# Attention's step on one Trainium2 core: the queries' projection ahead of the first outputs, the second outputs between the last tile's two halves of scores

## The chip, the cores and the metric

The kernel runs on one core of one Trainium2 chip. The metric is the device time of one execution in microseconds (us). The compute engines are TensorE (PE; its weight loads are listed apart as PEld), VectorE (DVE), ScalarE (ACT) and GpSimd (POOL). SyncE (SP) issues the transfers (DMA). TensorE writes its results to the banks of PSUM, and VectorE and ScalarE read them there. Each engine works through its own instructions in order; across engines the order is kept by semaphores, and `wait_ge(s, n)` holds an engine until semaphore `s` has reached `n`.

## The reference

The input x is 2048 tokens by 256 features. Four layers follow each other: softmax attention, a mixture of experts, a linear attention, and the same mixture of experts again. Each is added to the residual. The change touches the first layer only, which cut to its core is:

```python
h = layernorm(x)
q = h @ wq + bq                      # likewise k and v; 16 heads of 128 features
scores = einsum('bqhd,bkhd->bhqk', q, k) / sqrt(128)
attn = softmax(scores)               # over all 2048 keys
out = einsum('bhqk,bkhd->bqhd', attn, v)
x = x + out @ wo + bo
```

## The kernel before

**Steps.** `attention_stage` runs 64 steps: 16 heads, and for each head 4 blocks of 512 queries (`TB` = 512; `b` in the code is the block). Steps are numbered n, counted within a pair of heads by m. The first pair of heads and the last are unrolled, and the six between them are one hardware loop (`run`, L328). Each engine has a function `step` of its own, called once per step; the order of the calls in it is the order of the work on that engine. Nothing else plans the order.

**Precision.** Every operand is split in a high and a low part (`Kh`/`Kl`, `Qh`/`Ql`, `Vh`/`Vl`, `Oh`/`Ol`, `WOh`/`WOl`), and every product is three matmuls: high by high, high by low, low by high. Projections, scores and values take f16 parts, the outputs take f32 (fp32r) parts.

**One step.** A block of 512 queries is four tiles of 128 queries, t = 0 to 3. For each tile `score(n, t, half, ...)` (L462) makes the scores against 2048 keys in two halves of 1024 keys, 6 matmuls of 512 columns each. The front half lies in `front[t % 2]` (two PSUM buffers), the back half in `back` (one buffer for all tiles). So the back half of a tile has to wait until ScalarE has read the back half of the tile before: L466, on `exps_ready`. VectorE takes the largest score of each half (`maximum`, L720), negates the larger (`negate`), ScalarE makes the exponentials of both halves (`exponentials`, L625) and then their high part (`exps_hi`), VectorE (tiles 2 and 3) or POOL (tiles 0 and 1) the low part. SP's queue turns both parts by DMA (`turn`, L372), and two steps later they are multiplied by the values.

**What else TensorE does in a step.** Between the scores it makes, for other steps: the projection of values (V), of the next queries (Q) and of the next head's keys (K), each 6 matmuls of 512 columns into the one bank `mbank` (named `a_proj` in the trace); the product of the turned exponentials and the values, 48 matmuls in three pieces, into the bank `obank` (`a_out`); and the output projection `outputs` (L484) of the step two back. The latter is done in two parts of two tiles each, of 6 matmuls of 256 columns (L489), and both parts write the same bank `obank`. VectorE multiplies each by the inverse row sums and adds it to the residual (`add_first`, `add_second`, L769). So the second outputs wait until the first are added (`ya_added`), and the next values product waits until the second are added (`yb_added`, L510).

**The one projection bank.** `mbank` is read twice after each projection: by ScalarE for the high part (L606, L615, L619) and by VectorE for the low part (L702, L707). TensorE's projection of keys comes after that of queries and waits for `q_lo`, which `queries_lo` (L705) raises (L571).

**The order in TensorE's step around the change** (L547 to L577): front and back scores of tile 2; first outputs; projection of the next queries; second outputs; front and back scores of tile 3; projection of keys; first piece of the values product. **On VectorE** (L796 to L812): the two maxima of tile 2 and `negate`; `add_first`; `add_second`; `queries_lo`; the two maxima of tile 3 and `negate`; `keys_lo`; `exps_lo` of tile 2. **On ScalarE** (L673 to L683): exponentials of tile 2, `queries_hi`, `exps_hi` of tile 2, `keys_hi`, exponentials of tile 3.

Outputs exist from step 2 on (`has_rest`), that is in 62 steps. Queries are projected in all but the last step, keys in all but the last four.

Of the kernel before, what the change touches and what calls it, by code (L numbers as in the profile page):

```python
# [225 lines left out]
def attention_stage(nc, S, x_in, ident_in, wqkv_codes, wqkv_scales, wo_codes, wo_scales, bo):  # L226
# [13 lines left out]
    with ExitStack() as ctx:  # L240
# [39 lines left out]
        obank = ctx.enter_context(nc.psum_tensor("a_out", [P, TB], FP32))  # L280
# [5 lines left out]
        ya_made, yb_made = sem("ya_made"), sem("yb_made")  # L286
# [161 lines left out]
        def _(pe):  # L448
# [35 lines left out]
            def outputs(bank, a, ho, made):  # L484

                for i in range(2):
                    cols = slice((a + i) * P, (a + i + 1) * P)
                    for k, (o, w) in enumerate(((Oh, WOh), (Oh, WOl), (Ol, WOh))):
                        mm = pe.matmul(bank[:, i * DM:(i + 1) * DM], o[:, cols], w[ho][:, :],  # L489
                                       start=(k == 0), stop=(k == 2))  # L490
                mm.then_inc(made, 1)
# [23 lines left out]
            def step(n, pair, m, first, last):  # L515
                hh, b, qq = at(m)
# [29 lines left out]

                score(n, 2, 0, hh, qq)  # L547
                score(n, 2, 1, hh, qq)
                if has_rest:
                    pe.wait_ge(o_lo, n - 1)  # L550
                    if b == 2:
                        pe.wait_ge(wo_split, pair * 2 + (hh + 1))
                    outputs(obank, 0, h2, ya_made)
                if makes_values:
                    pe.wait_ge(v_lo, blocks_made(n))
                if first and m == 0:
# [2 lines left out]
                if makes_query:  # L559
                    hq, bq, _ = at(m + 1)  # L560
                    project(Q, hq, bq, q_made)
                if has_rest:
                    pe.wait_ge(ya_added, n - 1)
                    outputs(obank, 2, h2, yb_made)

                score(n, 3, 0, hh, qq)
                score(n, 3, 1, hh, qq)
                if not last:
                    if b == 0:
# [124 lines left out]
        def _(dve):  # L694
# [25 lines left out]
            def maximum(n, t, half):  # L720
                dve.wait_ge(scores_half, n * (2 * TPB) + (2 * t + half + 1))
                dve.tensor_reduce(halfmax[:, t, half:half + 1], half_of(t, half), AX.X, ALU.max).then_inc(half_ready, 1)  # L722
# [37 lines left out]
            def add_second(n, b, bank=obank[:, :]):  # L760

                dve.wait_ge(yb_made, n - 1)
                add_tiles(b, 2, bank).then_inc(yb_added, 1)
# [10 lines left out]
            def step(n, pair, m, first, last):  # L774
# [23 lines left out]
                negate(n, 2)  # L798
                if has_rest:
                    add_first(n, b2)  # L800
                    add_second(n, b2)
                if not (last and b == NB - 1):
                    queries_lo(hq, qn, n + 2)

                maximum(n, 3, 0)
                maximum(n, 3, 1)
                negate(n, 3)
                if first and m == 0:
# [1219 lines left out]
```

## Time and profile before

| | |
|---|---|
| median of 3 runs | 2878.86 us (2869.67 to 2879.72) |
| profiled execution, its own time | 2879.03 us |
| its span (first to last instruction) | 2877.2 us |
| around the span | 1.8 us |
| TensorE busy | 2723.5 us, 95% of the span |
| VectorE busy | 2041.0 us, 71% |
| ScalarE busy | 1623.8 us, 56% |
| POOL busy | 1252.4 us, 44% |
| mean granted clock of TensorE | 0.976 of full |

The profile is of one execution. Busy time of an engine is time in which some instruction of it runs; a matmul's end is modelled, so the starts of successive matmuls say more about TensorE's pace than their durations. In rows of a timeline the first number is the start in us from the start of the span, the second the time that it took, and a bracket at the end gives the idle time of that engine just before and the instruction that ended it. The attention layer fills the span from its start to about 1792 us.

### The profile page before, as it was taken

The numbers are of one execution on the slowest core, as the hardware profiler recorded it, in microseconds if no ns is written. First come the engines' busy times: TensorE is split into PE (matmuls) and PEld (weight loads), VectorE is DVE, ScalarE is ACT, GpSimd is POOL, SyncE is SP. The second block draws the span as 40 slices with busy tenths as digits, with TensorE's granted clock in tenths as the row PEclk, the third lists the DMA queues.
The fourth block names the chain that finished last, engine by engine and source line by source line (L and its number), as shares of the span: only waits on it lengthen the run. The fifth ranks groups of instructions, "written<-read, shape, count | busy, mean of one in ns | idle before, by whom it ended". The sixth has DMA issues, their size and how long they took to land. (4 is left out here: it accounts for less than half of the span.)

```text
span 2877.2 us, 39331 instructions
## 1 busy us (share of the span) xinstructions
PE 2723.5 (95%) x14112; PEld 1718.4 (60%) x14112; DVE 2041.0 (71%) x2696; ACT 1623.8 (56%) x2193; POOL 1252.4 (44%) x918
## 2 busy tenths in 40 slices
PE   5999999999999999999999998999999785999999
PEld 2444444444444444444444444788888675798888
DVE  6777777777777777776776775986666566996665
ACT  5767767776777677776777775532222343432222
POOL 3433433433433434434434332376555242386554
PEclk9999999999999999999999999999999876999999
DMA  4999889989899898898998997152322111162332
GB/s 124 161 163 171 164 164 159 168 164 163 165 171 155 165 179 145 167 177 147 171 175 152 160 161 142 50 134 72 90 80 55 45 30 45 45 150 66 80 92 72
DMA packets 1099053, 369.74 MB, mean 129 GB/s; under 512 B 1069552, under 2 KB 1081200, under 8 KB 1092848
## 3 DMA queue, kind: packets, MB, share of 16 engines
q1 hardware_dynamic: 1098864, 367.34, 65.6%
q8 instruction: 103, 1.69, 0.2%
q14 instruction: 86, 0.70, 0.1%
HBM read 94.11 MB, written 4.72 MB: 34 GB/s over the span
## 5 line engine op out<-in xcount | busy, mean ns | idle before, releaser
L423 POOL TENSOR_TENSOR a_exponentials_lo<-a_exponentials,a_exponentials_hi 128x1024 f16<-128x1024 f32 x128 | 273.0, 2133 | 1038.7 <-ACT a_exponentials_hi L644 1038.7
L644 ACT ACTIVATE a_exponentials_hi<-a_exponentials 128x2048 f16<-128x2048 f32 x256 | 488.9, 1910 | 2.2
L634 ACT ACTIVATE a_exponentials<-a_scores_front,a_negmax 128x1024 f32<-128x1024 f32 x256 | 284.8, 1112 | 314.0 <-DVE a_negmax L727 314.0
L722 DVE TENSOR_REDUCE a_halfmax<-a_scores_front 128x1 f32<-128x1024 f32 x256 | 312.8, 1222 | 201.4 <-PE a_scores_front L471 201.3
L479 PE MATMUL a_out<-a_turned_hi,a_values_hi 128*128 128x512 f16 x1008 | 382.0, 379 | 0.0
L479 PE MATMUL a_out<-a_turned_hi,a_values_lo 128*128 128x512 f16 x1008 | 382.0, 379 | 0.0
L722 DVE TENSOR_REDUCE a_halfmax<-a_scores_back 128x1 f32<-128x1024 f32 x256 | 312.8, 1222 | 18.4 <-PE a_scores_back L471 5.9
L1059 POOL TENSOR_TENSOR mr_e_inner_lo<-mr_e_inner,mr_e_inner_hi 128x512 fp32r<-128x512 f32 x160 | 219.3, 1370 | 236.8 <-ACT mr_e_inner_hi L1289 236.8
L1119 PE MATMUL mr_banks<-normed_hi,mr_e_w_hi 128*128 128x512 f32 x768 | 303.8, 396 | 1.4 <-ACT mr_weights_by_expert L1278 1.4
L1119 PE MATMUL mr_banks<-normed_lo,mr_e_w_hi 128*128 128x512 f32 x768 | 302.2, 393 | 0.0
L1119 PE MATMUL mr_banks<-normed_hi,mr_e_w_lo 128*128 128x512 f32 x768 | 300.4, 391 | 0.0
L740 DVE TENSOR_TENSOR a_exponentials_lo<-a_exponentials,a_exponentials_hi 128x2048 f16<-128x2048 f32 x128 | 295.0, 2304 | 1.9 <-ACT a_exponentials_hi L644 1.9
L634 ACT ACTIVATE a_exponentials<-a_scores_back,a_negmax 128x1024 f32<-128x1024 f32 x256 | 283.2, 1106 | 0.0
L424 POOL TENSOR_TENSOR a_exponentials_lo<-a_exponentials,a_exponentials_hi 128x1024 f16<-128x1024 f32 x128 | 273.2, 2134 | 0.0
L1289 ACT ACTIVATE mr_e_inner_hi<-mr_e_inner 128x512 fp32r<-128x512 f32 x156 | 98.4, 631 | 299.7 <-DVE mr_e_inner L1449 282.6
L1443 DVE TENSOR_TENSOR mr_e_inner<-mr_e_silu,mr_banks 128x512 f32<-128x512 f32 x160 | 110.0, 687 | 207.4 <-PE mr_banks L1119 207.2
L479 PE MATMUL a_out<-a_turned_lo,a_values_hi 128*128 128x512 f16 x1008 | 227.8, 379 | 0.0
L471 PE MATMUL a_scores_front<-a_keys_hi,a_queries_hi 128*128 128x512 f16 x512 | 195.5, 382 | 10.5 <-issue 9.0
L471 PE MATMUL a_scores_back<-a_keys_hi,a_queries_hi 128*128 128x512 f16 x512 | 194.6, 380 | 10.6 <-ACT a_exponentials L634 10.6
L1438 DVE TENSOR_TENSOR residual<-residual,mr_banks 128x1024 f32<-128x1024 f32 x160 | 195.0, 1219 | 13.1 <-PE mr_banks L1156 13.1
L471 PE MATMUL a_scores_back<-a_keys_hi,a_queries_lo 128*128 128x512 f16 x512 | 194.8, 380 | 0.0
L471 PE MATMUL a_scores_back<-a_keys_lo,a_queries_hi 128*128 128x512 f16 x512 | 194.6, 380 | 0.0
(291 smaller groups left out, 5980.6 us busy)
## 6 DMA issues: line engine op xcount, KB each, us to landing
mr_weights_by_feature<-weights_by_expert SPq DMA_DIRECT2D x30, 768.0 KB, 6.9
mr_e_raw<-in_experts_w SPq DMA_DIRECT2D x48, 384.0 KB, 3.2
mr_weights_by_feature<-weights_by_expert SPq DMA_DIRECT2D x28, 512.0 KB, 7.3
mr_weights_by_feature<-weights_by_expert SPq DMA_DIRECT2D x38, 256.0 KB, 5.0
a_codes<-in_wqkv_codes SPq DMA_DIRECT2D x16, 385.5 KB, 4.2
a_scales<-in_wqkv_scales SPq DMA_DIRECT2D x16, 384.0 KB, 4.4
a_turned_hi<-a_exponentials_hi SPq DMA_TRANSPOSE x256, 4.7
a_turned_lo<-a_exponentials_lo SPq DMA_TRANSPOSE x256, 5.0
```

The costliest lines, as they stand in the source:

```text
L423: pool.tensor_tensor(El[t][:, 0:HALF], E[t][:, 0:HALF], Eh[t][:, 0:HALF], ALU.subtract)
L424: pool.tensor_tensor(El[t][:, HALF:], E[t][:, HALF:], Eh[t][:, HALF:], ALU.subtract).then_inc(e_lo_pool, 1)
L471: mm = pe.matmul(bank[:, c * TB:(c + 1) * TB], q[qq][:, t * P:(t + 1) * P], k[hh][:, cols], start=(q is Qh and k is Kh), stop=(q is Ql))
L479: mm = pe.matmul(bank, (Vh if v == "h" else Vl)[hv][:, kt, :], (Th if e == "hi" else Tl)[qv][:, kt, :], start=(i == 0), stop=(i == len(PV) ...
L634: act.activation(E[t % 2][:, keys], half_of(t, half), ACT.Exp, bias=negmax[:, t:t + 1], scale=SCALE, accum_out=rowsum[qq][:, t, half:half ...
L644: act.activation(Eh[t % 2][:, :], E[t % 2][:, :], ACT.Copy).then_inc(e_hi, 1)
L722: dve.tensor_reduce(halfmax[:, t, half:half + 1], half_of(t, half), AX.X, ALU.max).then_inc(half_ready, 1)
L740: dve.tensor_tensor(El[i][:, :], E[i][:, :], Eh[i][:, :], ALU.subtract).then_inc(e_lo_dve, 1)
L1059: pool.tensor_tensor(X.Hl[q][:, :], X.h[q][:, :], fp(X.Hh[q][:, :]), ALU.subtract).then_inc(X.inner_lo, 1)
L1119: mm = pe.matmul(bank, w[i][:, cols], x[:, c, block_of(b)], start=(c == 0 and k == 0), stop=(c == KC - 1 and k == 2))
L1438: dve.tensor_tensor(x, x, out_ps[q], ALU.add).then_inc(X.out_added, 1)
L1443: dve.tensor_tensor(X.h[q][:, :], X.a[q][:, :], up_ps[q], ALU.mult).then_inc(X.up_used, 1)
```

## The change

In TensorE's step the projection of the next queries moves ahead of the first outputs, and the second outputs move from before the front scores of tile 3 to between its front and back scores. The waits move with them: `v_lo` now stands ahead of `o_lo` and `wo_split`, and `ya_added` stands behind the front scores of tile 3. In VectorE's step the maximum of the front scores of tile 3 comes ahead of `queries_lo`, and `add_second` comes behind `queries_lo`. The other engines' code is as it was. The number of instructions and their kinds are the same.

```diff
@@ TensorE's step
                 score(n, 2, 0, hh, qq)
                 score(n, 2, 1, hh, qq)
-                if has_rest:
-                    pe.wait_ge(o_lo, n - 1)
-                    if b == 2:
-                        pe.wait_ge(wo_split, pair * 2 + (hh + 1))
-                    outputs(obank, 0, h2, ya_made)
                 if makes_values:
                     pe.wait_ge(v_lo, blocks_made(n))
...
                 if makes_query:
                     hq, bq, _ = at(m + 1)
                     project(Q, hq, bq, q_made)
                 if has_rest:
+                    pe.wait_ge(o_lo, n - 1)
+                    if b == 2:
+                        pe.wait_ge(wo_split, pair * 2 + (hh + 1))
+                    outputs(obank, 0, h2, ya_made)
+
+                score(n, 3, 0, hh, qq)
+                if has_rest:
                     pe.wait_ge(ya_added, n - 1)
                     outputs(obank, 2, h2, yb_made)
-
-                score(n, 3, 0, hh, qq)
                 score(n, 3, 1, hh, qq)
@@ VectorE's step
                 negate(n, 2)
                 if has_rest:
                     add_first(n, b2)
-                    add_second(n, b2)
+
+                maximum(n, 3, 0)
                 if not (last and b == NB - 1):
                     queries_lo(hq, qn, n + 2)
-
-                maximum(n, 3, 0)
+                if has_rest:
+                    add_second(n, b2)
                 maximum(n, 3, 1)
                 negate(n, 3)
```

## Rows read from the trace of the kernel before

**Rows 1.** The page: busy us of each engine, share of the span, instructions.
```profile
PE 2723.5 (95%) x14112; PEld 1718.4 (60%) x14112; DVE 2041.0 (71%) x2696; ACT 1623.8 (56%) x2193; POOL 1252.4 (44%) x918
```
**Rows 2.** Stretches: length, busy us of each engine, TensorE's clock, DMA share, GB/s.
```profile
104.00:1790.00 1686.00, 1653.61 (x8027) 807.54 (x8025) 1206.92 (x1480) 1191.51 (x1531) 652.83 (x344) 1.00 0.91 163
```
**Rows 3.** Waits over the whole span: us in total, times, longest.
```profile
PE a_out L489 <- DVE residual L769: 21.8, 62, 1.7
```
**Rows 4.** Timeline of one step on TensorE, from the back scores of tile 2.
```profile
1004.10 0.38 PE L471 MATMUL a_scores_back<-a_keys_hi,a_queries_lo 128*128 128x512 f16 x1
...
1004.91 0.28 PE L489 MATMUL a_out<-a_wo_hi,a_out_lo 128*128 128x256 f32 x1
1005.04 0.39 PE L453 MATMUL a_proj<-a_normed_hi,a_wqkv_hi 128*128 128x512 f16 x1
...
1006.13 0.38 PE L453 MATMUL a_proj<-a_normed_hi,a_wqkv_lo 128*128 128x512 f16 x1
1006.83 0.39 PE L489 MATMUL a_out<-a_wo_hi,a_out_hi 128*128 128x256 f32 x1 [0.33 <-DVE residual L769]
...
1007.66 0.39 PE L471 MATMUL a_scores_front<-a_keys_hi,a_queries_hi 128*128 128x512 f16 x1
...
1008.96 0.38 PE L471 MATMUL a_scores_back<-a_keys_hi,a_queries_hi 128*128 128x512 f16 x1
...
1010.26 0.38 PE L453 MATMUL a_proj<-a_normed_hi,a_wqkv_hi 128*128 128x512 f16 x1
...
1011.55 0.38 PE L479 MATMUL a_out<-a_turned_hi,a_values_hi 128*128 128x512 f16 x1
```
**Rows 5.** Timeline of the same step on VectorE.
```profile
1003.23 1.23 DVE L722 TENSOR_REDUCE a_halfmax<-a_scores_front 128x1 f32<-128x1024 f32 x1
...
1005.91 0.87 DVE L769 SCALAR_TENSOR_TENSOR residual<-a_out,a_rowsum_inverse,residual 128x256 f32<-128x256 f32 x2
1007.85 0.88 DVE L769 SCALAR_TENSOR_TENSOR residual<-a_out,a_rowsum_inverse,residual 128x256 f32<-128x256 f32 x2 [1.07 <-PE a_out L489]
1008.94 0.75 DVE L707 SCALAR_TENSOR_TENSOR a_queries_lo<-a_proj,a_bias,a_queries_hi 128x512 f16<-128x512 f32 x1 [0.21 <-ACT a_queries_hi L619]
1009.61 1.22 DVE L722 TENSOR_REDUCE a_halfmax<-a_scores_front 128x1 f32<-128x1024 f32 x1
1010.74 1.22 DVE L722 TENSOR_REDUCE a_halfmax<-a_scores_back 128x1 f32<-128x1024 f32 x1
```
**Rows 6.** Timeline of the same step on ScalarE.
```profile
1008.13 0.20 ACT L634 ACTIVATION_READ_ACCUMULATOR a_exponentials<-a_scores_back,a_negmax 128x1 f32 x1
1008.22 0.68 ACT L619 ACTIVATE a_queries_hi<-a_proj,a_bias 128x512 f16<-128x512 f32 x1
...
1014.42 0.21 ACT L634 ACTIVATION_READ_ACCUMULATOR a_exponentials<-a_scores_back,a_negmax 128x1 f32 x1
```
**Rows 7.** Timeline of step 1, which has no outputs: weight loads after a wait.
```profile
81.56 0.20 ACT L634 ACTIVATION_READ_ACCUMULATOR a_exponentials<-a_scores_back,a_negmax 128x1 f32 x1
82.37 0.75 DVE L707 SCALAR_TENSOR_TENSOR a_queries_lo<-a_proj,a_bias,a_queries_hi 128x512 f16<-128x512 f32 x1 [3.00 <-ACT a_queries_hi L619]
81.81 0.10 PEld L471 LDWEIGHTS a_scores_back<-a_keys_hi,a_queries_hi 128*128 128x128 f16 x1 [0.46 <-ACT a_exponentials L634]
...
83.17 0.10 PEld L453 LDWEIGHTS a_proj<-a_normed_hi,a_wqkv_hi 128*128 128x128 f16 x1 [0.39 <-DVE a_queries_lo L707]
83.19 0.10 PEld L453 LDWEIGHTS a_proj<-a_normed_lo,a_wqkv_hi 128*128 128x128 f16 x1
```
**Rows 8.** Timeline of the next score tile on TensorE, and of POOL.
```profile
1015.87 0.38 PE L471 MATMUL a_scores_back<-a_keys_hi,a_queries_hi 128*128 128x512 f16 x1
1023.71 2.13 POOL L423 TENSOR_TENSOR a_exponentials_lo<-a_exponentials,a_exponentials_hi 128x1024 f16<-128x1024 f32 x1 [15.08 <-ACT a_exponentials_hi L644]
```
**Rows 9.** Waits of SP's queue from 200 to 1700 us: total, times, longest.
```profile
SPq L374 <- PE a_out L479: 250.3, 55, 5.4
```
**Rows 10.** Timeline of the last step on TensorE.
```profile
1762.50 0.39 PE L489 MATMUL a_out<-a_wo_hi,a_out_hi 128*128 128x256 f32 x1 [1.71 <-DVE residual L769]
```

## The prediction

> **What bounds the kernel now.** I read the busy shares first, then the table of stretches, the waits, and last the timelines of one step, engine by engine. TensorE leads with 95% [rows 1], and in the stretch of attention it is busy 1653.6 of 1686 us at the full granted clock, 1.00 [rows 2]: the higher of its two levels, 2.4 GHz, with nothing to win back. So a step lasts as long as TensorE's own stream plus what it waits. The waits name one place: the second outputs wait for the addition of the first, 62 times, once per step that has outputs [rows 3]. One of these took 1.71 us [rows 10], so the other 61 took (21.8 - 1.7) / 61 = 0.33 us each. All other engines have idle time in the step; they matter only where TensorE waits for them. The steps are alike, so I work out one of them and multiply.
>
> The listed idle time understates the loss. In the step shown [rows 4] matmuls of 512 columns follow each other every (1011.55 - 1008.96) / 12 = 0.216 us. From the last matmul of scores to the first of the projection, with six outputs between them and no wait, it is 1005.04 - 1004.10 = 0.94 us. From the last of the projection to the next scores, with six outputs and the wait, it is 1007.66 - 1006.13 = 1.53 us. The wait costs **0.59 us** a step: 0.33 idle, the rest the pipeline that runs empty and a weight load that nothing hides. The ceiling of what the change can bring is 61 x 0.59 = 36 us, and something in the last step.
>
> **The change part by part.** Nothing is added or removed, neither instruction nor DMA; only orders change on TensorE and VectorE. I rebuild the step from the last matmul of tile 2's back scores, at 1004.10 in both kernels, with the durations of before.
>
> *Projection ahead of the first outputs.* It can start at once: the bank was free long ago, as the scores of tile 2 alone take 2.6 us. It begins at 1004.10 + 0.22 = 1004.32, its last matmul at 1005.40. First outputs behind it, then the front scores of tile 3 at 1005.40 + 0.94 = 1006.34, and their last matmul at 1006.34 + 5 x 0.216 = 1007.42. Cost: none, the number of switches between f16 and f32 stays at four.
>
> *The old wait.* The last matmul of the first outputs stood 0.13 us ahead of what followed and took 0.28 us [rows 4], so it now ends at 1006.34 - 0.13 + 0.28 = 1006.49. VectorE starts 0.04 us after a releasing end (the second outputs end at 1007.66 - 0.13 + 0.28 = 1007.81, their addition starts at 1007.85, [rows 4, 5]), at 1006.53, and takes 0.87 us to 1007.40. TensorE's weight load follows a release by 0.05 us (82.37 + 0.75 to 83.17, [rows 7]): 1007.45. The load could have started at 1007.42, with the last matmul of scores. So **the wait of 0.59 us shrinks to 0.0 to 0.03 us**: it is covered by the six score matmuls, 1.3 us against an addition of 0.87. Without that cover it would be what it is now.
>
> *What is late next, first: the back scores of tile 3.* They want to start at 1007.42 + 0.94 = 1008.36 instead of 1008.96. They need the bank `back`, free when ScalarE has read tile 2's: its last piece ends at 1008.13 + 0.20 = 1008.33 [rows 6]. In step 1 the weight load came 0.05 us behind that instruction's end (81.76 to 81.81) and the next load 0.02 us later [rows 7], as if the first matmul had started at once. That gives 1008.38 to 1008.40: a new wait of 0.03 us, covered before by 0.6 us.
>
> *Second: the projection of keys.* It wants to start at 1008.39 + 6 x 0.216 = 1009.68, and needs `queries_lo`, which now stands behind the front maximum of tile 3. That maximum starts when the scores are there: 1007.42 + 0.38 + 0.04 = 1007.84; VectorE is free since 1007.40. The next instruction without a wait begins 1.13 us later (1009.61 to 1010.74, [rows 5]), at 1008.97; `queries_hi` has then ended (1008.22 + 0.68 = 1008.90, [rows 6]). It takes 0.75 us to 1009.72, the weight load comes at 1009.77, the first matmul in effect at 1009.79. This is a **new wait of 0.11 us**, and keys start at 1009.79 instead of 1010.26 [rows 4]: 0.47 us earlier. Nothing is queued behind the waiting load but TensorE's own stream.
>
> Here a rule of the Trainium skill speaks against the change. The row shows that a Vector instruction starts 0.09 us before the listed end of the one in front (9.61 + 1.22 = 10.83 against 10.74, [rows 5]). The page VectorE: DVE Perf Modes, section "The DRAIN you can't avoid", says that the next one does not start until the pipeline is empty. By that rule `queries_lo` would begin 0.09 us later and the step would gain 0.38 us, 22 us in all. I go by the row.
>
> *Third: the additions.* `add_second` starts at 1008.97 + 0.67 = 1009.64 and ends at 1010.51. The values product behind the keys wants to start at 1009.79 + 1.30 = 1011.09: covered by 0.5 us. The back maximum of tile 3 then starts at 1010.43 instead of 1010.74, so ScalarE's exponentials of tile 3 come some 0.3 us earlier too; they release the next step's back scores at 1014.63 against 1015.87 [rows 6, 8]. With TensorE 0.47 us earlier and ScalarE 0.3, 1 us of cover is left. POOL's split of the output weights waits for `add_second` in one step of four, 1.8 us longer than now; POOL is idle for 15 us there [rows 8]. SP's queue issues the same transfers from the same releases and waits for TensorE 250 us in 1500 [rows 9], though the DMA engines are 91% busy [rows 2]: it follows TensorE rather than holds it.
>
> *Sum.* Steps 2 to 59 project keys: 58 x 0.47 = 27.3 us. In steps 60 to 62 there are no keys, and the values product comes straight behind the scores: it starts at the release by `add_second`, 1010.56, against 1010.26 before, so these lose 0.3 us each, 0.9 in all. The last step has a wait of 1.71 us [rows 10], but its back scores hang on the exponentials, and gain about 0.5. Together 26.9 us, all in the span; the 1.8 us around it stay. Against the profiled execution's own 2879.03 us this gives **2852 us**. That execution is 0.2 us off the median of the three runs. They spread over 10 us, 0.35%; about 0.5% (14 us) is what a measurement of this kernel can tell from no change.
>
> Bounds of the unknown terms per step: the new waits together at best nothing (0.60 gained), at worst, if each of the three releases comes 0.1 us later than the rows say, 0.44 us of waits (0.2 gained, 12 us in all).
>
> **The rivals.**
> - *Neither new wait binds.* For it: the margins missed are 0.03 and 0.11 us, and the start of a matmul is modelled. Against it: in step 1 TensorE did wait for `queries_lo` [rows 7]. Gain 61 x 0.60 = 37 us: **2842 us**.
> - *The new waits are larger.* Three chains now end within 0.1 us of TensorE's need, each from another engine; any delay there is now paid in full. With 0.25 us gained in 58 steps, 14 us: **2864 us**. Against it: the steps repeat to a few hundredths.
> - *The softmax or the turning sets the step.* Were VectorE's and ScalarE's round or the transposes the true limit, TensorE would wait elsewhere for what it saves, and the time stays: **2879 us**. For it: DMA 91% busy. Against it: SP waits for TensorE, and the next scores' cover of 1 us.
> - *Slower: the queries' low part becomes the bound.* From the first front score of tile 3 to the keys there is now one chain over two engines: scores 1.08 + 0.42, maximum 1.13, `queries_lo` 0.75, release 0.07, together 3.45 us, against TensorE's own 3.34 us. It decides from the point where it is 0.47 us longer than this, for instance if the maximum of the front bank could not run beside the second outputs and waited for their end (1008.36 - 0.13 + 0.28 + 0.04 = 1008.55, 0.71 us later). Then keys start at 1010.50, 0.24 us later than before, 58 times: 14 us, **2893 us**. Against it: maxima ran beside matmuls into other banks before, at the same 1.22 us [rows 4, 5].
>
> **Chances.** The forecast 0.64; neither wait binds 0.09; larger waits 0.12; no change 0.08; slower 0.07. The forecast's own range is 2846 to 2858 us. Wanted is 8 in 10: I take in both neighbours and the runs' spread downward, 2841 to 2864 us. Faster by over 0.5% (below 2864.5): the first two and nearly all of the third, 0.83. Within 0.5%: 0.10. Slower: 0.07.
>
> **What would show it.** In the changed kernel's list of waits, the row of the outputs waiting for the residual's addition falls from 21.8 us to near nothing; in its place come waits of the weight loads of the keys' projection for `queries_lo`, and perhaps of the back scores for the exponentials, about 60 times each and small. The first matmul of keys stands 5.7 us behind the last of tile 2's back scores instead of 6.16, and a step is about 0.47 us shorter. TensorE's clock in attention stays at 1.00, all stages after it keep their lengths. I am wrong if keys start no earlier than before, if the values product waits for `add_second` in all steps, or if the next step's back scores wait for the exponentials.

## The result and the profile after

The changed kernel takes **2857.0 us** (median of 6 runs, 2848.2 to 2861.2), the kernel before beside it 2876.6 us. The ratio is 0.9933, with an interval of 0.9913 to 0.9952: 0.7% faster, some 19 us of 2877. Forecast were 2852 us and a gain of 27 us: the median lies 5 us above the forecast, inside its range of 2841 to 2864 us. The profiled execution took 2851.76 us with a span of 2849.8 us, 27.4 us less than that of before; this close match with the forecast is luck, as the section on the reasons shows.

The page of the changed kernel, busy us of each engine (before: [rows 1]):

```profile
PE 2713.0 (95%) x14112; PEld 1714.6 (60%) x14112; DVE 2049.1 (72%) x2696; ACT 1627.2 (57%) x2193; POOL 1253.1 (44%) x918
```

The changed kernel's stretch of attention, in the columns of [rows 2], to the last matmul `a_out<-a_wo_hi,a_out_hi`, which stands in the outputs before the very last and is called "the last outputs" below. It now starts at 1768.0 us instead of 1788.4:

```profile
104.00:1768.00 1664.00, 1648.81 (x8032) 807.83 (x8031) 1213.01 (x1477) 1196.12 (x1531) 652.99 (x344) 1.00 0.92 166
```

TensorE is idle there for 15 us, before for 32 of 1686. The rest of the gain is in time that counted as busy, as the forecast said of its 0.59 us.

The changed kernel's waits that touch the change (us in total, times, longest), against [rows 3]:

```profile
PEld a_proj L453 <- DVE a_queries_lo L707: 20.8, 51, 0.4
PEld a_out L489 <- DVE residual L769: 6.8, 40, 0.9
PE a_out L489 <- DVE residual L769: 0.4, 1, 0.4
PE a_out L479 <- DVE residual L769: 2.0, 3, 0.7
POOL a_wo_hi L414 <- DVE residual L769: 27.9, 14, 2.1
PE a_scores_front L471 <- issue: 11.0, 5, 2.3
```

The outputs' wait has gone from 21.8 us to 0.4. In its place stands the wait for `queries_lo`, once per step, seen on the weight loads alone (most of those 0.4 us a load would have idled anyway). The values product waits for the second addition in three steps only, 60 to 62. The last row is one that the forecast did not look at: five waits that no other engine ends, before `9.0, 5, 1.9`.

One step of the changed kernel on TensorE, from the last matmul of tile 2's back scores, as [rows 4]:

```profile
993.51 0.38 PE L471 MATMUL a_scores_back<-a_keys_hi,a_queries_lo 128*128 128x512 f16 x1
993.73 0.38 PE L453 MATMUL a_proj<-a_normed_hi,a_wqkv_hi 128*128 128x512 f16 x1
...
995.62 0.28 PE L489 MATMUL a_out<-a_wo_hi,a_out_lo 128*128 128x256 f32 x1
995.74 0.39 PE L471 MATMUL a_scores_front<-a_keys_hi,a_queries_hi 128*128 128x512 f16 x1
...
996.83 0.38 PE L471 MATMUL a_scores_front<-a_keys_hi,a_queries_lo 128*128 128x512 f16 x1
996.87 0.46 PE L489 MATMUL a_out<-a_wo_hi,a_out_hi 128*128 128x256 f32 x1
...
997.79 0.39 PE L471 MATMUL a_scores_back<-a_keys_hi,a_queries_hi 128*128 128x512 f16 x1
...
998.88 0.38 PE L471 MATMUL a_scores_back<-a_keys_hi,a_queries_lo 128*128 128x512 f16 x1
999.18 0.39 PE L453 MATMUL a_proj<-a_normed_hi,a_wqkv_hi 128*128 128x512 f16 x1
```

Keys start 999.18 - 993.51 = 5.67 us behind tile 2's last score; before it was 6.16. The same step on VectorE, as [rows 5]:

```profile
995.93 0.88 DVE L769 SCALAR_TENSOR_TENSOR residual<-a_out,a_rowsum_inverse,residual 128x256 f32<-128x256 f32 x2 [0.53 <-PE a_out L489]
997.24 1.23 DVE L722 TENSOR_REDUCE a_halfmax<-a_scores_front 128x1 f32<-128x1024 f32 x1 [0.43 <-PE a_scores_front L471]
998.38 0.74 DVE L707 SCALAR_TENSOR_TENSOR a_queries_lo<-a_proj,a_bias,a_queries_hi 128x512 f16<-128x512 f32 x1
999.04 0.87 DVE L769 SCALAR_TENSOR_TENSOR residual<-a_out,a_rowsum_inverse,residual 128x256 f32<-128x256 f32 x2
```

And the step's weight loads that follow a wait or, in the middle, come right behind the exponentials:

```profile
996.86 0.19 PEld L489 LDWEIGHTS a_out<-a_wo_hi,a_out_hi 128*128 128x128 f32 x1 [0.15 <-DVE residual L769]
...
997.79 0.10 PEld L471 LDWEIGHTS a_scores_back<-a_keys_hi,a_queries_hi 128*128 128x128 f16 x1
...
999.18 0.10 PEld L453 LDWEIGHTS a_proj<-a_normed_hi,a_wqkv_hi 128*128 128x128 f16 x1 [0.42 <-DVE a_queries_lo L707]
```

The first wait costs about nothing: the load could not have come before 996.83, with the last matmul of scores. The back scores' load stands 0.05 us behind the exponentials on ScalarE, whose last piece ends at 997.54 + 0.20 = 997.74:

```profile
997.54 0.20 ACT L634 ACTIVATION_READ_ACCUMULATOR a_exponentials<-a_scores_back,a_negmax 128x1 f32 x1
```

From the last output to these scores it is 0.16 us, where 0.12 us is what passes without a wait (995.62 to 995.74), so some 0.04 us. The keys' wait is 999.18 - (998.88 + 0.216) = 0.084 us.

**The length of a step** I read as the distance between successive starts of `a_out_lo` on VectorE. A regular step went from 27.09 to 26.62 us: the 0.47 of the forecast. Yet from step 2 to step 60 attention gained 1581.12 - 1558.58 = 22.5 us, and not 58 x 0.47 = 27.3. The difference lies mostly in five steps, the ones across which the hardware loop turns (from step 15 to 16, and so on), where the loop's code starts again at its top:

| the five steps across a turn, us | | | | | |
|---|---|---|---|---|---|
| before | 29.09 | 29.02 | 29.12 | 28.94 | 29.10 |
| changed | 29.01 | 30.59 | 29.10 | 28.97 | 28.99 |

Such a step contains one of the five waits named `issue`. The first front scores behind a turn, of the kernel before:

```profile
468.77 0.39 PE L471 MATMUL a_scores_front<-a_keys_hi,a_queries_hi 128*128 128x512 f16 x1 [1.83 <-issue]
```

and of the changed kernel, at the second turn, with the weight loads that follow:

```profile
679.80 0.39 PE L471 MATMUL a_scores_front<-a_keys_hi,a_queries_hi 128*128 128x512 f16 x1 [2.11 <-issue]
```

```profile
680.89 0.10 PEld L471 LDWEIGHTS a_scores_back<-a_keys_hi,a_queries_hi 128*128 128x128 f16 x1
681.22 0.15 PEld L471 LDWEIGHTS a_scores_back<-a_keys_lo,a_queries_hi 128*128 128x128 f16 x1 [0.23 <-issue]
681.64 0.15 PEld L471 LDWEIGHTS a_scores_back<-a_keys_hi,a_queries_lo 128*128 128x128 f16 x1 [0.27 <-issue]
...
684.20 0.15 PEld L453 LDWEIGHTS a_proj<-a_normed_hi,a_wqkv_lo 128*128 128x128 f16 x1 [0.27 <-issue]
```

Two things are seen. The wait at the turn is longer than before by what the step gained or less, so the step across a turn takes 29.0 to 29.1 us either way, and once 30.59. And once, behind the second turn, the loads come every 0.43 us instead of every 0.216. The changed kernel's stretches around it show TensorE's clock (columns as in [rows 2]; the last three numbers of a row are granted clock, DMA share and GB/s):

```profile
660.00:680.00 20.00, 17.89 (x90) 8.96 (x89) 14.68 (x20) 14.82 (x19) 8.43 (x4) 1.00 0.86 147
681.20:684.40 3.20, 3.20 (x9) 1.22 (x8) 1.61 (x2) 0.00 (x0) 0.00 (x0) 0.50 1.24 138
684.60:700.00 15.40, 15.40 (x77) 7.51 (x76) 9.71 (x11) 9.97 (x13) 5.80 (x3) 1.00 0.57 103
```

In the 3.2 us of the middle stretch the clock is 0.50, the lower level of 1.2 GHz. That costs about 30.59 - 29.0 = 1.6 us.

### The profile page after: what moved, and what is told of

The parts are those of the page before. It is cut to its first block and busy times, and to the rows that moved or that the text cites. A ratio compares the mean times of both kernels' runs of the same rounds, so it can differ in the third digit from the quotient of the medians.

```text
span 2849.8 us, 39331 instructions
## 1 busy us (share of the span) xinstructions
PE 2713.0 (95%) x14112; PEld 1714.6 (60%) x14112; DVE 2049.1 (72%) x2696; ACT 1627.2 (57%) x2193; POOL 1253.1 (44%) x918
## 5 line engine op out<-in xcount | busy, mean ns | idle before, releaser
L740 DVE TENSOR_TENSOR a_exponentials_lo<-a_exponentials,a_exponentials_hi 128x2048 f16<-128x2048 f32 x128 | 302.4, 2362 | 1.9 <-ACT a_exponentials_hi L644 1.9
L471 PE MATMUL a_scores_front<-a_keys_hi,a_queries_hi 128*128 128x512 f16 x512 | 195.3, 381 | 12.6 <-issue 11.0
L1439 DVE TENSOR_TENSOR residual<-residual,mr_banks 128x1024 f32<-128x1024 f32 x160 | 195.0, 1219 | 12.4 <-PE mr_banks L1157 12.4
```

The costliest lines, as they stand in the source:

```text
L471: mm = pe.matmul(bank[:, c * TB:(c + 1) * TB], q[qq][:, t * P:(t + 1) * P], k[hh][:, cols], start=(q is Qh and k is Kh), stop=(q is Ql))
L740: dve.tensor_tensor(El[i][:, :], E[i][:, :], Eh[i][:, :], ALU.subtract).then_inc(e_lo_dve, 1)
L1439: dve.tensor_tensor(x, x, out_ps[q], ALU.add).then_inc(X.out_added, 1)
```

## The experiments

All ratios are against the kernel before, run beside them on the same chip, so that they can be laid beside the 0.9933 of the changed kernel. In the expectations the end of attention of the changed kernel is given as 1765 us; that number was misread, the right one is 1768.0. It shifts no comparison of theirs by more than these 3 us.

### The changed kernel once more

No edit.

> The changed kernel once more, to find out why its profiled execution is 27 us shorter than that of before and the medians only 20 us. Theory A (the clock after attention): attention ends at 1765 us in every execution, 27 us earlier than before, and what varies from run to run is the granted clock in the stages behind it; then the span of a run follows its mean clock, about 2 us for each 0.001, and at an equal clock the two kernels lie 26 to 28 us apart. Theory B (thin covers): the new waits sit within 0.1 us of TensorE's need, so some executions lose in attention what others gain; then this profile's attention ends several us from 1765 while the clock of the stages behind is as before. Ratio to before by A 0.990 to 0.993, by B 0.993 or more.

Measured: ratio 0.9935 (0.992 to 0.9951), median 2860.7 us; profiled span 2861.8 us. The last outputs start at 1769.3, 1.3 us later than in the first profile, and regular steps are 26.62 again. From the last `a_out_lo` to the end this execution took 1090.9 us, the first one 1080.2. So Theory A is right about the place: 10.7 of the 12 us between two executions of one kernel arise behind attention. It is wrong about the size: at an equal mean clock of 0.974 this kernel took 2860.4 us (one execution) and the kernel before beside it 2880.7 (median of three), 20 us apart and not 26 to 28, and the ratio of 0.9935 lies outside the 0.990 to 0.993 that it gave. The same stretch of the linear layer, first in the changed kernel's first profile:

```profile
2250.00:2300.00 50.00, 44.36 (x267) 39.96 (x267) 30.45 (x37) 20.86 (x24) 23.90 (x25) 0.89 0.00 1
```

and in the second, moved by 1.2 us:

```profile
2251.20:2301.20 50.00, 45.53 (x248) 40.65 (x247) 27.67 (x31) 15.54 (x18) 23.34 (x25) 0.81 0.00 1
```

The clock is 0.89 in one and 0.81 in the other, and TensorE begins 267 against 248 matmuls in the 50 us.

### The first outputs stay where they were

```diff
 # TensorE, against the changed kernel; VectorE as changed
+                if has_rest:
+                    ...            # waits of the first outputs
+                    outputs(obank, 0, h2, ya_made)
                 ...                # v_lo
                 if makes_query:
                     project(Q, hq, bq, q_made)
-                if has_rest:
-                    ...
-                    outputs(obank, 0, h2, ya_made)
                 score(n, 3, 0, hh, qq)
                 ...                # second outputs, back scores of tile 3
```

> The changed kernel with one part undone: the first outputs stay ahead of the queries' projection; the second outputs and VectorE's order are as changed. Theory A (the front scores of tile 3 and ScalarE's exponentials set the rest of the step): the front scores start at the same moment in either order, so do the maximum, the queries' low part and the keys; attention ends within 2 us of the changed kernel's 1765 us, and the outputs' wait for the addition vanishes altogether, since the projection covers it too. Theory B (the early projection matters, since ScalarE and VectorE get the queries sooner): the keys' wait for the queries' low part grows and the gain shrinks by 10 us or more.

Measured: ratio 0.9927 (0.9909 to 0.9944), regular steps 26.62, last outputs at 1768.1. The only wait in the step shown, on the weight loads of this kernel:

```profile
999.08 0.10 PEld L453 LDWEIGHTS a_proj<-a_normed_hi,a_wqkv_hi 128*128 128x128 f16 x1 [0.41 <-DVE a_queries_lo L707]
```

The step is as long to the hundredth without the projection's move. That part of the change is worth nothing: once the second outputs stand behind the front scores of tile 3, the first addition is early enough either way, and the keys wait for the same `queries_lo`, which hangs on those scores.

### VectorE's order undone

```diff
 # VectorE, against the changed kernel; TensorE as changed
                 if has_rest:
                     add_first(n, b2)
+                    add_second(n, b2)
                 ...                # queries_lo
-                if has_rest:
-                    add_second(n, b2)
+                maximum(n, 3, 0)   # moved from ahead of queries_lo
                 maximum(n, 3, 1)
```

> The changed kernel with VectorE's order of before (first addition, second addition, queries' low part, front maximum of tile 3) and TensorE's order as changed. Theory A: the second addition can't begin before the second outputs end (1008.55 in the times of the prediction), takes 0.87 us and pushes the queries' low part to 1009.33 to 1010.08; keys start at 1010.15 instead of 1009.79. So a step gains 0.11 us over before instead of 0.47, steps 60 to 62 some 0.58: 8 to 9 us in all, a span of some 2868 us, and the keys' wait for the queries' low part is 0.7 us instead of 0.4 by the weight load's idle time. Theory B (only TensorE's order matters, VectorE's is incidental): a span within 3 us of the changed kernel's.

Measured: ratio 0.9985 (0.9972 to 0.9998), regular steps 26.98 (computed: 0.11 gained, 26.98), span 2868.7 us (computed 2868). That the span fits is chance: the last `a_out_lo` starts at 1787.3 us instead of 1790.0, so attention gained 2.7 us and not the computed 8 to 9, and behind it this execution took 5.8 us less than that of before. Its waits:

```profile
PEld a_proj L453 <- DVE a_queries_lo L707: 38.6, 51, 0.8
PE a_proj L453 <- DVE a_queries_lo L707: 16.5, 58, 0.4
```

TensorE's new order alone brings next to nothing: `queries_lo` stands behind the second addition and so behind the second outputs, and the keys pay for it. TensorE's order needs VectorE's; whether VectorE's alone would bring anything was not run.

### The projection's move alone

```diff
 # TensorE, against the kernel before; VectorE as before
-                if has_rest:
-                    ...
-                    outputs(obank, 0, h2, ya_made)
                 ...
                     project(Q, hq, bq, q_made)
                 if has_rest:
+                    ...
+                    outputs(obank, 0, h2, ya_made)
                     pe.wait_ge(ya_added, n - 1)
                     outputs(obank, 2, h2, yb_made)
```

> The kernel before with only the queries' projection moved ahead of the first outputs; the second outputs follow the first directly, VectorE's order is that of before. Theory A (what matters is what lies between the two outputs): nothing covers the addition now. The wait's release comes at 1007.45 in the times of the prediction, the front scores of tile 3 at 1007.45 + 0.83 = 1008.28 instead of 1007.66: 0.62 us longer in 61 steps, 38 us, a span of some 2915 us. Theory B (the projection's early place is a gain of its own): no more than 10 us longer than before.

Measured: ratio 1.012 (1.0099 to 1.0142), regular steps 27.71, 0.62 more than before, as computed. The last `a_out_lo` comes 34.3 us later than before, not 38, mainly as the steps across a turn did not grow with the others. The wait for the addition:

```profile
PE a_out L489 <- DVE residual L769: 60.8, 62, 1.7
```

Both parts of the outputs now stand back to back, and the wait of 21.8 us has nearly tripled. What covered part of it before was the projection, and the 0.59 us of the forecast is what was left uncovered. Six matmuls between the two outputs are not enough by themselves, for the kernel before has six too. Its rows show why they fell short, which the forecast did not ask:

```profile
1004.52 1.23 DVE L722 TENSOR_REDUCE a_halfmax<-a_scores_back 128x1 f32<-128x1024 f32 x1
1005.78 0.21 DVE L727 TENSOR_SCALAR a_negmax<-a_halfmax 128x1 f32<-128x1 f32 x1
```

The first outputs end at 1004.91 + 0.28 = 1005.19, but VectorE is busy with tile 2's back maximum and its negation, and starts the addition only at 1005.91 [rows 5], 0.72 us later. In the changed kernel the outputs come later in the step, VectorE is free by then (it idles 0.53 us before the addition), and the same 1.3 us of matmuls cover the addition. Started at 1005.23 the addition would have ended at 1006.10, ahead of the projection's last matmul at 1006.13 (an estimate from these rows). So the old loss hangs on VectorE's order as much as on TensorE's. Making the addition ahead of the back maximum, with TensorE's order as it was, is an obvious rival to this change, and was not tried; it would hold up that maximum by the addition's 0.87 us.

This run also shows the turn: its steps across a turn take 29.02 to 29.19 us, although its regular steps are 1.1 us longer than those of the changed kernel, and the `issue` waits are 1.1 to 1.3 us.

### TensorE's loop written out, for both kernels

```diff
 # the driver of TensorE's steps; the other engines keep the loop
-            with engine.Fori(1, PAIRS - 1) as pair:
+            for pair in range(1, PAIRS - 1):
                 for m in range(SPP):
                     step(pair * SPP + m, pair, m, False, False)
```

> The changed kernel with TensorE's hardware loop over the six middle pairs of heads written out; nothing else is changed. In the traces the step across the loop's end takes 29.0 to 29.1 us whatever the order, against 27.09 (before) and 26.62 (changed) for the others. Theory A (the wait of 2.1 to 2.3 us at each turn is TensorE fetching instructions after its branch, which a straight line does not need, and the half clock that follows one of the five is its consequence): all steps are then 26.62 us, no half clock occurs, attention's last outputs come at 1767.9 - 5 x 2.4 - 1.6 = 1754 us instead of 1767.9. Theory B (the instructions have to be fetched in any case, so waits of the same total come elsewhere in the line): attention within 3 us of 1767.9.

> The kernel before with the same unrolling. Theory A (the loop's turn swallows the change's gain of one step in eight, and gives once a stretch of half clock on top): here the wait was 1.7 to 1.9 us with no half clock behind it, so attention ends at 1788.3 - 5 x 2.0 = 1778 us, and the two unrolled kernels lie 24 us apart in attention instead of 20.4. Theory B (the five turns have nothing to do with the missing gain): the two unrolled kernels lie 20 us apart as well.

Measured: changed 0.9886 (0.9868 to 0.9905), before 0.9972 (0.9962 to 0.9983). On TensorE the `issue` waits ahead of the front scores are gone. Step 2 to step 60 takes 1548.45 us for the changed kernel (1558.58 with the loop) and 1572.46 for before (1581.12). So TensorE's turns cost the kernels 10.1 and 8.7 us, and the change gains 24.0 us there without them against 22.5 with them. Both Theories A gave more: last outputs at 1754 and 1778 us, measured 1760.5 and 1782.1, which is 21.6 us apart and lies between the 24 of Theory A and the 20 of Theory B. The steps across the other engines' turns still vary: 26.93 to 27.80 us for the changed kernel, 27.09 to 27.51 for before, as VectorE has a turn of its own there, which shows in the waits of the changed kernel with TensorE's loop written out:

```profile
DVE a_halfmax L732 <- issue: 17.5, 5, 4.1
```

Hence the next pair.

### All engines' loops written out, for both kernels

```diff
 # run(), for every engine
-            with engine.Fori(1, PAIRS - 1) as pair:
+            for pair in range(1, PAIRS - 1):
```

> The kernel before with the loop over the six middle pairs of heads written out on every engine. With TensorE alone unrolled the step across the old turn took 27.09 to 27.51 us. Theory A (what was left was the other engines' own turn): all steps take 27.09 us; from step 2 to step 60 attention takes 58 x 27.09 = 1571 us instead of 1581. Theory B (the rest has another cause, or straight-line code stalls elsewhere): steps of 27.3 us and more remain, or new waits for instructions add up to more than 2 us.

> The changed kernel with the loop written out on every engine. Theory A (the prediction's gain per step is right, and the turns of the loop took the missing part): from step 2 to step 60 it takes 58 x 26.64 = 1545 us, 26 us less than the unrolled kernel of before, while the two kernels with the loop differ by 22.5 us there. No half clock in the steps. Theory B (something else ate it): the two unrolled kernels differ by less than 24 us there.

Measured: before 0.9972 (0.9961 to 0.9983), changed 0.9895 (0.9879 to 0.9912). The steps of before are 27.09 us, those across the former turns too (only steps 58 and 59 differ, 27.23 and 26.95); those of the changed kernel are 26.65 to 26.66, one in four 26.73, with three near the end at 26.93, 26.80 and 26.51. No wait named `issue` is left ahead of the front scores, and no stretch of half clock. Step 2 to step 60: 1571.30 and 1547.39, a gain of 23.9 us. Of the turns Theory A is right: without them those steps are regular and gain like the others. In size it is not: it wanted 26 us, and 23.9 is just under Theory B's border of 24. What is missing is in the changed kernel's steps: the regular one is 0.03 to 0.04 us longer here than in the loop, and one in four 0.07 us longer yet, where it was one in eight. In the step shown, the front maximum starts at 1016.41 and `queries_lo` at 1017.57, 1.16 us behind it, where the looped kernel has 998.38 - 997.24 = 1.14. The keys' load of this step, one of the longer ones, came 0.12 us behind the end of `queries_lo`; in the regular step after it, the second row, it is 0.06:

```profile
1018.44 0.10 PEld L453 LDWEIGHTS a_proj<-a_normed_hi,a_wqkv_hi 128*128 128x128 f16 x1 [0.45 <-issue]
1045.11 0.10 PEld L453 LDWEIGHTS a_proj<-a_normed_hi,a_wqkv_hi 128*128 128x128 f16 x1 [0.39 <-DVE a_queries_lo L707]
```

Hundredths of a us on the chain through `queries_lo` are now paid in full; the kernel before has slack there and stays at 27.09. The longer steps are those with b = 0, whose TensorE waits once more ahead of the keys, for `w_split`; whether that is the cause was not tried. Why straight-line code adds hundredths is open.

### The new wait removed: a short low part

```diff
 # VectorE; from step 8 on the low part of the queries is made for 128 of 512 columns
-                                         ...out=Ql[q][:, :]
+                                         ...out=Ql[q][:, 0:width]
```

From step 8 on this kernel leaves out the low part of three queries in four.

> The changed kernel with the queries' low part computed for 128 of its 512 columns only, from step 8 on (the other columns keep old values), so VectorE's instruction is some 0.4 us shorter and the keys' projection is released earlier. Theory A (that release is what TensorE still waits for): the keys' wait goes, the 0.084 us a step with it, 52 x 0.084 = 4 us over attention. Theory B (the back scores of tile 3, 0.03 us late for the exponentials, or the maximum bind right behind it): less than 1 us.

Measured: ratio 0.9888 (0.987 to 0.9906). Regular steps are 26.53, 0.09 less than 26.62: the new wait's 0.084 us, and no more, so nothing else is waiting close behind it. But attention ends 10 us earlier, not 4. The surplus is mostly in the five steps across a turn: 27.77 to 28.63 us, with

```profile
PE a_scores_front L471 <- issue: 4.4, 5, 1.0
DVE a_halfmax L722 <- issue: 23.4, 5, 5.0
```

and no half clock. The second row is VectorE at its own turn: it starts the first maximum behind the turn 16.75 to 17.61 us after the step's `a_out_lo`, against 16.26 to 16.45 in the changed kernel, where the front scores release it. In four of the five TensorE then waits 0.6 to 0.9 us for the exponentials. So in this run VectorE's turn ends last and the step hangs on it. Why a shorter operation of VectorE, some 5 us ahead of the turn, shortens TensorE's own wait at the turn is not settled; no single point from which the turn would be counted fits this kernel, before and the projection's move alone together.

### The version that the experiments point to

```diff
 # against the changed kernel:
 # TensorE: the first outputs stay ahead of the queries' projection; its loop is written out
 # VectorE: steps without outputs keep the old order
                 if has_rest:
                     add_first(n, b2)
+                else:
+                    queries_lo(hq, qn, n + 2)
                 maximum(n, 3, 0)
-                if not (last and b == NB - 1):
+                if has_rest and not (last and b == NB - 1):
                     queries_lo(hq, qn, n + 2)
```

> TensorE's loop unrolled, first outputs left ahead of the projection, second outputs between the two halves of tile 3, and VectorE's new order only in steps that have outputs (steps 0 and 1 keep the queries' low part ahead of the front maximum). Theory A: 1 us less than the unrolled changed kernel, from steps 0 and 1, where the new order made the first outputs come 1.0 us later; attention ends at 1753 us, ratio to before 0.987. Theory B (the start's difference is scatter of the first stage): no difference from the unrolled changed kernel.

> All engines unrolled, first outputs ahead of the projection, second outputs between the two halves of tile 3, VectorE's new order only in steps with outputs. Theory A: some 3 us less than with TensorE alone unrolled (the five steps there took 26.87 to 27.76 us instead of 26.62), attention's last outputs start near 1754 us, ratio to before 0.987. Theory B: no gain over the kernel with TensorE alone unrolled, 0.988.

Measured: 0.9882 (0.9865 to 0.99), median 2844.9 us, and with all loops written out 0.9886 (0.987 to 0.9902), median 2843.0 us. Both beat the changed kernel by some 12 to 15 us. Nearly all of that is the loop: the changed kernel with TensorE's loop written out has 0.9886, and neither can be told from it, nor from each other. Theory A's 0.987, with last outputs at 1753 and 1754 us, is missed in both: they start at 1757.5 and 1758.0. The first `a_out_lo` stands at 103.63 us in the former, at 105.90 in the changed kernel with TensorE's loop written out, and at 104.39 in the latter. Counted from the first `queries_lo` in each, that is 71.2, 71.8 and 70.5 us, so the old order in steps 0 and 1 is worth 0.6 and 1.3 us by these; over all profiles kernels with the old order there take 70.5 to 71.4 us and those with the new one 71.8 to 72.1, about 1 us apart.

## Why the prediction was right, and where it was not

**What bounds.** Right. The outputs' wait was the loss, its true size 0.59 rather than the listed 0.33, and TensorE's stream set the step before and after.

**The step.** Right to a few hundredths at every point, each counted from tile 2's last score:

| | forecast | changed kernel |
|---|---|---|
| projection's last matmul | 1.30 | 1.30 |
| front scores of tile 3, first | 2.24 | 2.23 |
| second outputs' weight load | 3.35 | 3.35 |
| back scores of tile 3, first | 4.28 to 4.30 | 4.28 |
| `queries_lo` starts | 4.87 | 4.87 |
| keys, first matmul | 5.69 | 5.67 |
| a step shorter by | 0.47 | 0.47 |

The first release, by the addition, binds by the predicted 0.0 to 0.03: the second outputs' load came 0.03 us behind the scores' last matmul. The two new waits are there as forecast: 0.04 us for the exponentials (0.03) and 0.084 us for `queries_lo` (0.11). The short low part confirms it from the other side: take three quarters of `queries_lo` away and a step gains 0.09.

**The rule on the pipeline.** `queries_lo` follows the maximum without a wait and starts at 998.38, while the maximum is listed to 997.24 + 1.23 = 998.47: 0.09 us ahead of its end, as in the rows of before [rows 5]. The step gained 0.47 us, not 0.38. This does not refute the section of the Trainium skill (VectorE: DVE Perf Modes, "The DRAIN you can't avoid") that the forecast set against it. The section does say that the next operation does not start until the pipeline is empty, but it ends its paragraph with "A next op that is not held starts earlier", which the forecast left out. The trace agrees with that second sentence; no run here shows how a listed end and an empty pipeline stand to each other.

**What the parts are worth.** The forecast priced the order as a whole and did not ask which part carries it. The runs do: the second outputs' place together with VectorE's order is worth all of it, the projection's move nothing; with VectorE's order undone 0.11 of the 0.47 is left, and the projection's move alone costs 0.62.

**The sum: the step that failed** is "Steps 2 to 59 project keys: 58 x 0.47 = 27.3 us". The unit was right, the multiplier was not; "the steps are alike" was not checked at the loop's turn. From the step lengths of the two profiled executions:

| term, us gained | forecast | measured |
|---|---|---|
| 53 steps not across a turn | 24.9 | 23.9 |
| five steps across a turn | 2.4 | -1.4 |
| steps 60 to 62 | -0.9 | -0.6 |
| the last step | +0.5 | +0.5 |
| the first values product behind the last step | 0 | -0.5 |
| start, steps 0 and 1 | 0 | -1.5 |
| attention | 26.9 | 20.4 |

The 23.9 and not 24.9: one step in eight takes 26.70 and not 26.62, as its keys' load comes later yet (0.47 to 0.48 us idle before it, put down to `issue`, for 0.41 to 0.42), and the steps in the first and last pair of heads, which are straight-line code, 26.66. The turns: the gain of 0.47 is lost in all five, as the loop's wait grows by it, and the half clock costs 1.6 once; that one is in both profiles of the changed kernel and in that of the kernel with the first outputs left (at the second, the fourth and the third turn), and in none of before, of VectorE's order undone or of the projection's move alone. It came only in runs whose `issue` waits are all over 2.1 us, once in the five of each, and not behind the longest of them. Turns and half clock together explain 3.7 of the 6.5 us missing. The start: the changed order holds in steps 0 and 1 too, where there are no outputs to gain from, and there `queries_lo` stands behind a maximum for nothing. It starts at 51.87 and 83.87 instead of 50.60 and 82.37, and the first of all at 32.02 instead of 31.77; so 0.25 us is the scatter of the start and 1.25 us the order. With VectorE's order undone it is gone: from the first `queries_lo` to the first `a_out_lo` that kernel takes 70.8 us, as before, and the changed kernel 72.1.

A cross-check without the loop: with all loops written out the difference over steps 2 to 60 is 23.9 us. So even there 27.3 would have been missed, by the longer straight-line steps.

One more slip of the forecast bears on nothing here: with 0.44 us of waits its worst case would gain 0.60 - 0.44 = 0.16 us a step and some 10 us in all, not 0.2 and 12.

**The stages behind attention** do not keep their lengths from one execution to the next, in any kernel, and this is what carries the profiled execution to 27.4 us while the medians differ by 19.6. From the last `a_out_lo` to the end it took 1087.2 us in the profile of before and 1080.2 in the changed kernel's, for the same code; in the second profile of the changed kernel 1090.9, in that of the first outputs left 1087.5, of VectorE's order undone 1081.4, of before with TensorE's loop written out 1079.0. Of the thirteen profiles five lie at 1078.4 to 1081.4 us and eight at 1085.0 to 1090.9, some 7 us apart in the mean, and the changed kernel itself is found in both groups. 27.4 = 20.4 in attention + 7.0 behind it, and the 7.0 is such a draw. The gain that belongs to the change is 20.4 us, and the ratio's 19 (14 to 25) agrees.

**The rivals.** That neither new wait binds is refuted by the 0.084 us. "Larger waits" came nearest in size (14 us against 20) but not in mechanism: no release came later. "The softmax sets the step" and "slower" are refuted by the step of 26.62; yet the latter's chain is the real next bound: scores, maximum, `queries_lo`, release is what keys wait for in every run with VectorE's new order. Against the wish "all stages after it keep their lengths" stands the paragraph above. SP and POOL behaved as said: POOL's split of the output weights waits 2.1 us at the longest (before 0.3), and nothing follows from it.

**What stays open:** why the wait at the turn fills up to the same length of step for steps of 26.62 to 27.71 us, and less so with the short low part; what makes the half clock fall behind one turn and not the next; what puts an execution in one or the other group behind attention; and whether an earlier addition on VectorE, or VectorE's new order alone, would have done as much.

## What to carry to other kernels

A single step can be computed to hundredths from the timeline of before, if the release latencies are taken from places in the same trace where the same pair of engines already waits. Before multiplying it, list the lengths of all steps once: the steps across a hardware loop's turn, and the first and last steps, follow other limits, and a gain ahead of a turn can be eaten by it. Where several orders are changed at once, undo each alone: here one of the three moves was worth nothing and could have stayed out. And ask of a wait not only what covers it but also when its releaser could have begun: here the addition stood behind a maximum before it stood in TensorE's way.

## What the runs showed of the hardware

- **A hardware loop's turn costs TensorE time that no engine releases.** With a loop body of eight steps TensorE stood 1.7 to 1.9 us at each turn before and 2.1 to 2.3 us after the change; written out, none. Written out on TensorE alone, before gains 8.7 us over its five turns and the changed kernel 10.1, one half clock included. On the page the instruction packets of q8 are 94 instead of 103 with TensorE's loop written out. The step across the turn took 28.9 to 29.2 us for regular steps of 26.62, 26.98, 27.09 and 27.71 where no half clock fell into it, and TensorE resumed 13.8 to 14.1 us after that step's `a_out_lo` in all of these. With the short low part it resumed after 12.4 to 12.6 us. What it waits for no run shows.
- **VectorE has a turn of its own, behind TensorE's.** It shows where TensorE's ends early: 17.5 us in five waits with TensorE's loop written out, 23.4 us with the short low part.
- **A half clock can follow a pause of about two us.** Six matmuls behind a pause of 2.11 us the granted clock was 0.50 over the 3.2 us shown. It came behind 3 of the 15 turns with pauses of 2.1 to 2.3 us, once in each of three profiles, and behind none of the 20 with 0.8 to 2.0 us. What decides between them is not shown.
- **An instruction of VectorE that waits for nothing starts 0.08 to 0.09 us before the listed end of the one in front**: `queries_lo` at 998.38 behind the maximum listed to 998.47, the second addition at 999.04 behind `queries_lo` listed to 999.12.
- **The clock of the linear layer differs from execution to execution** of one kernel: 0.89 and 0.81 over the same 50 us. The time behind attention lies in two groups some 7 us apart, and both occur on one chip (1081.0 and 1081.4 us for two kernels, 1087.5 and 1090.9 for two others).
